# Finishing attention heads in pairs on VectorE in a two-layer graph attention kernel

### What is the reference?

```python
h = einsum('bnd,do->bno', x, W)                     # 8 heads of 64
s1, s2 = h_head @ a1, h_head @ a2                   # per node and head
scores = leaky_relu(s1[..., :, None] + s2[..., None, :] (+ bias), 0.2)
att = softmax(where(adj > 0, scores, -big), axis=-1)
head_out = att @ h_head                             # relu in layer 0
x = layernorm(x + concat(head_out))                 # twice, layer 0 then layer 1
```

### What was edited?

Two heads (2k and 2k+1) now share one buffer `total`, and `den`, `inv` and `o` hold two heads. At step 0 of every second head `weights` runs for both heads before it, and at step 6 `combine` and `add_residual` do the same; in the heads between, none of the three runs. In the last head (G = 31) head 30 is finished alone, as before, and head 31 in pairs of tiles, as before. The counts that semaphores are waited for follow from that.

```diff
-        total = [sb(f"total{k}", [P, T, KD], fp32) for k in range(2)]
-        den = sb("den", [P, T, 1], fp32)
-        inv = sb("inv", [P, T, 1], fp32)
-        o = sb("o", [P, T, K], fp32)
+        total = [sb(f"total{k}", [P, TWO, T, KD], fp32) for k in range(2)]
+        den = sb("den", [P, TWO, T], fp32)
+        inv = sb("inv", [P, TWO, T], fp32)
+        o = sb("o", [P, TWO, T, K], fp32)
...
+            def weights(G, heads, tiles, step):
...
+                nc.vector.tensor_scalar(den[:, heads, tiles], pair[:, heads, tiles, K], inv_bound[q][:, 0:1], TINY,
                                         ALU.mult, ALU.max).then_inc(dens, 1)
...
+                nc.vector.reciprocal(inv[:, heads, tiles], den[:, heads, tiles]).then_inc(dens, 1)
...
+            def combine(G, heads, tiles, step):
...
+                weight_of = inv[:, heads, tiles].rearrange("p h (t a) -> p h t a", a=1).to_broadcast([P, ch, ct, K])
+                sums = total[G // TWO % 2][:, heads, tiles, 0:K]
...
+                    nc.vector.tensor_tensor(o[:, heads, tiles, :], sums, weight_of, ALU.mult).then_inc(combined, 1)
+
+            def residual_of(G, heads, tiles):
+
+                n = heads.stop - heads.start
+                h = G % H
+                x_h = xs[graph(G // H)][:, tiles, h * K:(h + n) * K].rearrange("p t (h c) -> p h t c", h=n)
+                nc.vector.tensor_tensor(x_h, o[:, heads, tiles, :], x_h, ALU.add).then_inc(residual, 1)
...
-                        if G > 0 and it == 0:
-                            weights(G - 1, slice(0, T), 2 * (G - 1))
+                        if it == 0 and G > 0 and G % TWO == 0:
+                            weights(G - TWO, BOTH, slice(0, T), G - TWO)
+                        if it == 0 and last:
+                            weights(G - 1, FIRST, slice(0, T), G - 1)
...
-                        if G > 0 and it == (LAST_RESIDUAL_AT if last else RESIDUAL_AT):
-                            combine(G - 1, slice(0, T), 2 * (G - 1))
-                            add_residual(G - 1)
+                        if G > 0 and G % TWO == 0 and it == RESIDUAL_AT:
+                            combine(G - TWO, BOTH, slice(0, T), G - TWO)
+                            add_residual(G - TWO, BOTH, G // TWO - 1)
+                        if last and it == LAST_RESIDUAL_AT:
+                            combine(G - 1, FIRST, slice(0, T), G - 1)
+                            add_residual(G - 1, FIRST, G // TWO)
```

More of the change, by code:

```diff
@@ L54 @@
 CHUNK = 2
+TWO = 2
 NCHUNK = T // CHUNK
@@ L878, in read_near @@
                 parts = acc[n % ACCS][:, 0:(b - a) * W2].rearrange("p (t k c) -> p t k c", k=2, c=KD)
-                nc.vector.tensor_tensor(total[G % 2][:, a:b, :], parts[:, :, 0, :], far[n % 2][:, 0:b - a, :], ALU.add)\
+                nc.vector.tensor_tensor(total[G // TWO % 2][:, G % TWO, a:b, :], parts[:, :, 0, :], far[n % 2][:, 0:b - a, :], ALU.add)\
                   .then_inc(acc_read, 1)
-            def weights(G, tiles, step):
+            def weights(G, heads, tiles, step):
                 u, h = divmod(G, H)
-                q = graph(u)
-                dve.wait_ge(acc_read, acc_group(G, tiles.stop - 1)[0] + 1)
+                q, pair = graph(u), total[G // TWO % 2]
+                dve.wait_ge(acc_read, acc_group(G + heads.stop - 1 - heads.start, tiles.stop - 1)[0] + 1)
@@ L887, in weights @@
                 dve.wait_ge(bounds, BOUNDS * (u + 1))
-                nc.vector.tensor_scalar(den[:, tiles, :], total[G % 2][:, tiles, K:KD], inv_bound[q][:, 0:1], TINY,
+                nc.vector.tensor_scalar(den[:, heads, tiles], pair[:, heads, tiles, K], inv_bound[q][:, 0:1], TINY,
                                         ALU.mult, ALU.max).then_inc(dens, 1)
                 dve.wait_ge(dens, step + 1)
-                nc.vector.reciprocal(inv[:, tiles, :], den[:, tiles, :]).then_inc(dens, 1)
+                nc.vector.reciprocal(inv[:, heads, tiles], den[:, heads, tiles]).then_inc(dens, 1)
@@ L892, in weights @@
                 if h == 0:
[L894 to L899, removed]
+                    nc.vector.tensor_scalar(empty[q][:, :, 0], den[:, 0, :], TINY, None, ALU.is_equal).then_inc(empties, 1)
+            def combine(G, heads, tiles, step):
+                ch, ct = heads.stop - heads.start, tiles.stop - tiles.start
+                weight_of = inv[:, heads, tiles].rearrange("p h (t a) -> p h t a", a=1).to_broadcast([P, ch, ct, K])
+                sums = total[G // TWO % 2][:, heads, tiles, 0:K]
@@ L900, in combine @@
                 dve.wait_ge(dens, step + 2)
                 if layer(G // H) == 0:
-                    nc.vector.scalar_tensor_tensor(o[:, tiles, :], total[G % 2][:, tiles, 0:K], 0.0, weight_of,
+                    nc.vector.scalar_tensor_tensor(o[:, heads, tiles, :], sums, 0.0, weight_of,
                                                    ALU.max, ALU.mult).then_inc(combined, 1)
                 else:
-                    nc.vector.tensor_tensor(o[:, tiles, :], total[G % 2][:, tiles, 0:K], weight_of, ALU.mult)\
-                      .then_inc(combined, 1)
@@ L908, in add_residual @@
-            def add_residual(G):
+                    nc.vector.tensor_tensor(o[:, heads, tiles, :], sums, weight_of, ALU.mult).then_inc(combined, 1)
[4 more added lines that the diff above has]
+                nc.vector.tensor_tensor(x_h, o[:, heads, tiles, :], x_h, ALU.add).then_inc(residual, 1)
+            def add_residual(G, heads, step):
@@ L909, in add_residual @@
                 u, h = divmod(G, H)
-                x_h, o_h = xs[graph(u)][:, :, h * K:(h + 1) * K], o[:, :, :]
-                dve.wait_ge(combined, G + 1)
-                wait(dve, filled, fills_before(G))
+                dve.wait_ge(combined, step + 1)
+                wait(dve, filled, fills_before(G + heads.stop - 1 - heads.start))
                 if h == 0 and layer(u) == 0:
                     dve.wait_ge(x_in[u], 16 * PAIRS)
-                nc.vector.tensor_tensor(x_h, o_h, x_h, ALU.add).then_inc(residual, 1)
+                residual_of(G, heads, slice(0, T))
@@ L917, in _ @@
+            BOTH, FIRST, SECOND = slice(0, TWO), slice(0, 1), slice(1, 2)
+            DONE_LAST = HEADS // TWO
             RESIDUAL_AT, LAST_RESIDUAL_AT = 6, 3
@@ L929, in fill_tile @@
                     dve.wait_ge(empties, u + 1)
-                wait(dve, residual, heads)
+                wait(dve, residual, heads // TWO)
                 x_t = xs[q][:, t, :]
@@ L936, in norm_stats @@
                 if t == 0:
-                    dve.wait_ge(residual, H * (u + 1))
+                    dve.wait_ge(residual, H // TWO * (u + 1))
                     dve.wait_ge(filled, T * (u + 1))
@@ L948, in finish_pair @@
                 tiles = slice(k * PAIR, (k + 1) * PAIR)
[L949 to L952, removed]
+                weights(G, SECOND, tiles, step)
+                combine(G, SECOND, tiles, step)
+                dve.wait_ge(combined, DONE_LAST + k + 1)
                 if k == 0:
-                    dve.wait_ge(residual, G)
+                    dve.wait_ge(residual, DONE_LAST)
                     dve.wait_ge(filled, T * UNITS)
-                nc.vector.tensor_tensor(x_h, o[:, tiles, :], x_h, ALU.add).then_inc(residual, 1)
-                dve.wait_ge(residual, G + k + 1)
+                residual_of(G, SECOND, tiles)
+                dve.wait_ge(residual, DONE_LAST + k + 1)
                 for t in range(tiles.start, tiles.stop):
@@ L1055, in _ @@
                             k = it - (T - PAIRS)
-                            finish_pair(k, 2 * (HEADS - 1) + 2 * k)
+                            finish_pair(k, HEADS + 2 * k)
         @block.tensor
```

### What did one profiled run look like?

How to read it: one execution, slowest core, us unless ns; L and a number is a source line. 1 busy time by engine, 2 the same in 40 slices (tenths; PEclk the granted TensorE clock), 3 DMA queues, 4 the chain that set the end, 5 groups by cost and what they waited for, 6 DMA issues and landing times.

```text
span 504.9 us, 20257 instructions; the slowest of 8 cores (500.3 to 505.0 us)
## 1 busy us (share of the span) xinstructions
PE 441.4 (87%) x8955; PEld 411.6 (82%) x8956; DVE 403.1 (80%) x832; ACT 373.1 (74%) x500; POOL 179.5 (36%) x285
## 2 busy tenths in 40 slices
PE   2997689999997988899979999999979999878670
PEld 2876578999987987789969999999969999878670
DVE  0457647767798789687987998788979997999994
ACT  3236486767684897999957788999857888999504
POOL 0006313321332433444422545345313525555213
PEclk9989598999998899999999999999989999989895
DMA  7930996310202612011004111110012112420004
GB/s 223 317 140 33 301 329 221 76 69 30 84 4 46 254 61 71 3 43 46 3 1 133 45 45 44 44 45 3 3 33 102 45 44 89 126 86 3 3 3 166
DMA packets 16023, 43.14 MB, mean 85 GB/s; under 512 B 1856, under 2 KB 4544, under 8 KB 15680
## 3 DMA queue, kind: packets, MB, share of 16 engines
q1 hardware_dynamic: 15504, 41.78, 25.3%
q10 hardware_dynamic: 432, 0.07, 0.1%
HBM read 37.39 MB, written 4.46 MB: 83 GB/s over the span
## 4 chain that ended last, share of the span: by engine, by line
PE 50%; DVE 27%; issue 10%; ACT 7%; DMA 3%; POOL 2%; ACTq 0%; DVEq 0%; POOLq 0%
PE acc L1090 26%; PE wide L1126 9%; DVE neg L845 5%; PE wide L1113 4%; PE misc L1113 4%; DVE xs L932 3%; ACT neg L537 3%; DVE total L879 2%; DVE far L870 2%; ACT xT L537 2%; DMA att_blocks<-in_A 2%; PE acc L1126 2%; DVE o L905 1%; DVE pos L852 1%; DVE y_parts L858 1%
## 5 line engine op out<-in xcount | busy, mean ns | idle before, releaser
L537 ACT ACTIVATE neg<-rows,sd 128x1024 fp8e4<-128x1024 f32 x168 | 182.2, 1141 | 3.5 <-DMA rows<-s_home 3.5
L1090 PE MATMUL acc<-y_parts,pos 128*128 128x65 f16 x2816 | 124.1, 197 | 19.1 <-DVE y_parts L858 13.6
L1090 PEld LDWEIGHTS acc<-y_parts,pos 128*128 128x128 fp8e4 x2816 | 110.0, 100 | 26.2 <-issue 10.7
L1090 PE MATMUL acc<-y_parts,neg 128*128 128x65 f16 x2816 | 123.1, 197 | 0.0
L466 POOL TENSOR_TENSOR y<-h_ones,pvq 128x260 f32<-128x260 f32 x128 | 94.5, 763 | 73.5 <-DVE y_parts L858 55.6
L1090 PEld LDWEIGHTS acc<-y_parts,neg 128*128 128x128 fp8e4 x2816 | 105.8, 100 | 0.0
L474 POOL TENSOR_TENSOR y_parts<-y,y_parts 128x260 f16<-128x260 f32 x64 | 47.2, 757 | 141.9 <-ACT y_parts L545 141.8
L1090 PEld LDWEIGHTS acc<-y_parts,adj_rows 128*128 128x128 fp8e4 x1792 | 60.5, 98 | 3.3 <-DVE total L879 1.5
L1090 PE MATMUL acc<-y_parts,adj_rows 128*128 128x65 f16 x1792 | 61.5, 194 | 1.4 <-DVE y_parts L858 1.4
L537 ACT ACTIVATE adj_rows<-rows,sd 128x1024 fp8e4<-128x1024 f32 x56 | 60.9, 1141 | 0.0
L1126 PE MATMUL wide<-weight,xT 128*128 128x272 f32 x160 | 44.0, 421 | 3.2 <-issue 2.8
(11 more groups left out here) (140 smaller groups left out, 630.7 us busy)
## 6 DMA issues: line engine op xcount, KB each, us to landing
rows<-s_home SPq DMA_DIRECT2D x31, 512.0 KB, 4.6
adj_rows<-in_adjT SPq DMA_DIRECT2D x16, 512.0 KB, 9.3
xs<-in_x SPq DMA_DIRECT2D x8, 512.0 KB, 10.7
out_x<-xs SPq DMA_DIRECT2D x8, 512.0 KB, 2.9
weight<-in_W SPq DMA_DIRECT2D x4, 512.0 KB, 15.7
xT<-in_xT SPq DMA_DIRECT2D x4, 512.0 KB, 11.2
xs<-in_xT SPq DMA_DIRECT2D x4, 512.0 KB, 11.1
neg<-in_W0T SPq DMA_DIRECT2D x1, 1024.0 KB, 8.2
```

Source lines behind the costliest of these rows:

```text
L537: nc.scalar.activation(edge_bufs(G)[0][:, t, :], s_ps[:, :] if G == 0 else rows[G % ROW_BUFS][:, :], ACT.Sign, bias=sd[graph(u)][:, t, H + ...
L1090: last = nc.tensor.matmul(acc[bank % ACCS][:, at:at + KD], edge[:, t, cols], y_parts[G % 2][:, k, t, part], start=(t == 0 and part == 0), ...
```

### What were the times without the change?

| what | value |
|---|---|
| time, median of 3 runs | 505.1 us (504.14 to 505.43) |
| profiled execution, its own time | 507.01 us |
| its span on the slowest core | 505.0 us |
| TensorE matmuls busy | 441.4 us (87%) |
| VectorE busy | 403.1 us (80%), 832 instructions |
| ScalarE busy | 373.1 us (74%) |
| GpSimd busy | 179.5 us (36%) |

### What did the forecast say?

The prediction took the limit to change hands between TensorE and VectorE. It counted 3.3 us saved where VectorE sets the pace, took off 1 us for the grouping, and expected 502.8 us, range 500.2 to 505.7.

### Faster or slower?

About level: a run takes 0.4% less time than it did.

The changed kernel took 503.1 us (median of 20 runs) where the kernel before took 505.32 us in the runs beside it; the ratio is 0.996, with a 95% interval of 0.9944 to 0.9976. That is faster by 0.4%, and close to the 502.8 us forecast. In some runs the cores of a die have a lower granted clock and take longer; the medians in us are over all runs and the ratios leave those out, so a ratio need not be the quotient of the two medians beside it.

What follows compares the result with a forecast made beforehand.

Steps and rivals of the forecast that it cites:

- What bounds the kernel: From 320 to 350 us TensorE is busy throughout, so saved VectorE work buys nothing; from 380 to 410 us VectorE is busy 29.55 us.
- The saved VectorE time: In finishing two heads, merged instructions take 2.93 us instead of 3.60: about 0.65 us per pair, 15 pairs, near 10 us.
- the 2.93 us that was forecast: Merged finish of two heads on VectorE: two wide instructions of 1.24 us each and two narrow ones, some 0.45 us together.
- The 28 us taken for two heads: Time assumed for two heads, used to turn some 150 us paced by VectorE into 5 merged pairs.
- How much of it lies on the path: Only savings inside stretches where VectorE sets the pace count: some 150 us, 5 pairs, 3.3 us.
- the chain's 27%: VectorE's share of the span in the chain of waits that ended last; TensorE had 50% and issue time 10%.
- The cost of grouping: At step 6 of every second head 2.5 us stands where 1.4 us stood, and the last pair isn't merged: 1 us lost.
- The strongest way to the other side: VectorE falls 1.1 us behind, scaled copies come late, TensorE idles in some six places: 508 us; slower by over 0.3% had 0.16.

### Why the time came out near the forecast, and why the reason was another

**The main cause.** The change gained because it takes the finish (`combine` and `add_residual`, 1.3 us) out of heads 5, 13 and 21, where it stood in VectorE's order ahead of the first instruction on the next unit's scores, for whose result TensorE stops its matmuls. Before, TensorE waited 3.1 to 3.5 us there in each of three units, 10.2 us in all; after, 6.5 us. Moving those three finishes behind the score instructions, and nothing else, took the kernel of before to a ratio of 0.9905 (interval 0.9874 to 0.9937; 501.63 us beside 505.34): all of the gain and more, with no instruction fewer. Two things add up there. The wait itself is 3.7 us shorter in the changed kernel, and the matmuls right behind it, which then often run at the lower granted clock, lost 4.3 us per core before and 2.3 us after.

**What bounds the kernel.** The forecast said that the limit changes hands between TensorE and VectorE, and that where TensorE is busy all the time VectorE work buys nothing. The traces bear that out: between the first and the second of the three waits the kernel of before took 101.4 us and the changed one 101.8, between the second and the third 100.7 and 101.0 us (means of 8 cores, without the waits and the slowed matmuls). Merging eight pairs in the early stretches alone gave a ratio of 1.0024 (0.9997 to 1.005), but that is a net of one shorter and two longer waits for the scores and so no proof. Late in the kernel the forecast read VectorE's 29.55 busy microseconds of 30 as VectorE setting the pace, although TensorE had 30 of 30 in the same row. VectorE work does count there, but the next two steps show for how much.

**The saved VectorE time.** The sum was 0.65 us per pair and near 10 us in all; the merged set takes the 2.93 us that was forecast, and VectorE's busy time fell by 10.9 us. This step was right. (The 28 us taken for two heads fits too: the three places are some 110 us or eight heads apart.)

**How much of it lies on the path.** This is the step that failed. It took the chain's 27% for VectorE with most of its 10% of issue time as 150 us in which each saved microsecond counts, five pairs or 3.3 us. With both heads finished at the same places by instructions of their own the ratio was 0.9975 (0.9943 to 1.0007), against 0.996 with merging, so the saved instructions are worth about 0.15%, 0.8 us, and by the two intervals at most some 0.5% or 2.6 us. The traces agree on the size: in the last 115 us of TensorE's work, where five pairs lie, the merged kernel was 1.1 us shorter than the one with the same places and instructions of its own for each head. So this term measured about 1 us in place of 3.3, and the term that mattered, TensorE's wait for the scores with 3.7 us and the slow matmuls behind it with 2.0 us, stood at nothing. The share of a chain says how long an engine was on it, not which of its instructions another engine waited for; the row that said it was TensorE's wait for the scores (10.2 us in three places), which the forecast did not use.

**The cost of grouping.** The forecast took 1 us off for the double block at step 6 of every second head. It was mis-sized. With twelve pairs merged, and those at heads 6, 14 and 22 finished head by head, the kernel was 1.1% slower than before (interval 1.0061 to 1.0159), 4.3 to 5.6 us; and with only the three pairs merged it stood at 0.9891 (0.9861 to 0.992), 2.4 us by the medians or 3.5 us by the ratio below the full change. So the twelve other merges cost 2.4 to 5.6 us by the two comparisons. Part of how is in the traces. A double block at head 12 or 20 makes VectorE later for the scores in the head after it: TensorE's wait in the second unit was 4.21 us with it and 3.55 us without, where head 13 kept its finish, and 2.61 against 2.08 us, where head 13 had none. And in the last stretch finishing pairs together cost 2.2 us before merging gave 1.1 us back.

**The strongest way to the other side.** The forecast gave 508 us for the case that VectorE falls behind by the double block where four tiles are also filled and before the norm statistics, the scaled copies come late, TensorE idles, and doesn't get it back. The outcome is real in part: the kernel with twelve pairs merged took 510.99 us beside 505.34. The path is only partly the one forecast. TensorE did idle longer, but for the scores (11.2 us against 10.2), not for the scaled copies: its wait for those was 14.4 to 16.4 us over the eight cores, against 15.0 to 17.4 us before. In the changed kernel this was outweighed by a larger gain than the 3.3 us set against it, not absent.

**How the number came out.** The 2.2 us measured are a difference of two larger effects, of which the forecast had neither at its size: 4.6 to 5.5 us gained by freeing heads 5, 13 and 21 (three pairs merged, 500.70 us beside 505.34, ratio 0.9891), and 2.4 to 3.5 us given back by the double blocks elsewhere. The two errors nearly cancel, and that the forecast lay within 0.3 us was luck.

What stays open: what the saved instructions are worth by themselves in the time without the profiler (finishing two heads together without merging gave 0.9975, and its interval reaches to 1.0007, so that it gains by itself is not shown either), which head's double block costs how much, and moving `sum_x` (1.2 us), which still stands ahead of the score instruction in the second and third unit and was not tried.

### What carries over to other kernels?

Before merging or moving work on an engine that runs in order, list what the bottleneck engine waits for there, line by line, and look at which instructions stand ahead of each awaited one; putting 1.3 us of work that nobody waits for behind 0.2 us that someone waits for gained 0.7 to 0.95% here (501.63 us beside 505.34, ratio 0.9905), more than the change that took 10.9 us off the same engine. When a change both merges and regroups, run the regrouping without the merging, and the merging at a few places only: all fifteen pairs gave 0.4%, the right three gave 1.1%, and the other twelve lost 1.1%. Look at such a place on every core: the time is that of the slowest one, and the clock behind the same wait differed from core to core. A time that lands on the forecast is not evidence for the forecast's reason.

### What did the runs show of the hardware that was not expected?

The pause of TensorE costs more than its length. In the second unit of the kernel before, behind a wait of 3.55 us, groups of 16 matmuls took 1.07 to 1.09 us and eight wide ones 3.76 us, at a granted clock of 0.50 (its lower level, 1.2 GHz); ahead of the wait TensorE had been busy all the time at 1.00 (2.4 GHz). With the finish moved, behind a wait of 2.22 us on the same core, they took 0.68 and 1.97 us at 1.00. In the second and third unit the transpose and the three groups behind the wait took 3.15 us at full pace and 4.4 to 5.8 us where the clock had fallen, so one fall cost 1.3 to 2.6 us in these groups.

It does not follow from the length of the wait alone. Behind that same wait of 2.22 us, five of the eight cores had slow matmuls and three had not. All places of the eight kernels, 24 in each:

| wait for the scores, us | places | of them slow behind the wait |
|---|---|---|
| 1.25 to 1.35 | 32 | 0 |
| 1.79 to 1.81 | 8 | 2 |
| 2.01 to 2.08 | 32 | 14 |
| 2.16 to 2.23 | 16 | 8 |
| 2.54 to 2.62 | 32 | 25 |
| 2.81 to 2.82 | 8 | 8 |
| 3.12 to 3.14 | 16 | 13 |
| 3.49 to 3.57 | 16 | 16 |
| 4.14 to 4.22 | 32 | 32 |

With the finish moved the waits shrank by 4.0 us and the slowed matmuls lost 2.5 us less per core. The mean of the eight core spans fell from 501.0 to 495.8 us in the runs side by side, but the slowest core, which sets the time, only from 503.5 to 499.5 us: in the profiled execution core 1 ran slow in all three places and ended at 500.5 us, core 2 in one of them and ended at 492.7.
